# A deeper ring for probabilities, values in fours, and start-up work moved from VectorE to GpSimd

**Profile.** The page is one execution under the profiler, slowest core; times in us unless marked ns, Lnnn a source line. Parts: engine busy times, 40 slices in busy tenths (PEclk is TensorE's granted clock), DMA queues, the critical chain, the costliest instruction groups (busy, mean ns, idle before and its releaser), DMA issues.

```text
span 565.2 us, 11932 instructions
## 1 busy us (share of the span) xinstructions
PE 519.9 (92%) x3738; PEld 317.2 (56%) x3738; DVE 482.7 (85%) x1012; ACT 466.6 (83%) x1082; POOL 306.5 (54%) x419
## 2 busy tenths in 40 slices
PE   0889999999999999999999999999999999989870
PEld 0447888755465555556665666565555555654340
DVE  8988989988999989998889999888898866655794
ACT  3885654888788889897988889998999999989981
POOL 6023477567868578724355666174355734745343
PEclk9989999999999999999999999999999999999996
DMA  8411406404540452563245552438337345432544
GB/s 258 130 42 35 120 2 212 145 2 155 172 146 20 154 168 73 145 214 104 95 151 196 186 188 82 172 121 195 114 122 239 110 156 178 154 137 82 189 142 130
DMA packets 36287, 76.80 MB, mean 136 GB/s; under 512 B 11392, under 2 KB 25728, under 8 KB 32080
## 3 DMA queue, kind: packets, MB, share of 16 engines
q1 hardware_dynamic: 32992, 67.89, 37.2%
q0 software_dynamic: 3232, 8.15, 4.2%
HBM read 53.45 MB, written 25.07 MB: 139 GB/s over the span
## 4 chain that ended last, share of the span: by engine, by line
PE 66%; DVE 13%; ACT 8%; DMA 6%; issue 5%; SPq 0%; POOL 0%; POOLq 0%; ACTq 0%; DVEq 0%
PE ps_m L1253 18%; PE ps_e L1275 16%; PE ps_gu L1330 11%; PE ps_d L1350 8%; DMA we<-scr_w 6%; PE ps_o L1293 5%; ACT prob L845 5%; DVE mx L1083 3%; DVE y_all L1140 3%; PE ps_m L1256 2%; PE ps_gu L1205 2%; PE ps_m L1302 1%; ACT y_all L812 1%; DVE stats L948 1%; PE ps_gu L1217 1%
## 5 line engine op out<-in xcount | busy, mean ns | idle before, releaser
L1083 DVE TENSOR_REDUCE mx<-ps_m 128x1 f32<-128x512 f32 (+3 forms) x640 | 362.9, 605 | 53.6 <-PE ps_m L1256 26.5
L845 ACT ACTIVATE prob<-ps_e 128x512 bf16<-128x512 f32 (+3 forms) x592 | 298.9, 545 | 38.8 <-PE ps_e L1275 33.9
L1253 PE MATMUL ps_m<-k_z,q_st 128*128 128x512 bf16 (+3 forms) x640 | 220.2, 353 | 1.2 <-DVE mx L1083 1.0
L1275 PE MATMUL ps_e<-qte,k_z 128*128 128x512 bf16 (+3 forms) x592 | 196.7, 352 | 2.5 <-ACT prob L845 0.8
L754 POOL TENSOR_TENSOR work<-u_sb,work 128x256 f32<-128x256 f32 x94 | 68.6, 731 | 91.1 <-DVE work L1128 88.9
L1253 PEld LDWEIGHTS ps_m<-k_z,q_st 128*128 128x128 bf16 x640 | 61.4, 96 | 69.6 <-DVE mx L1083 45.6
L1275 PEld LDWEIGHTS ps_e<-qte,k_z 128*128 128x128 bf16 x592 | 56.2, 97 | 63.4 <-ACT prob L845 43.1
L767 POOL TENSOR_TENSOR h_lo<-work,h_hi 128x256 fp32r<-128x256 f32 x63 | 46.4, 738 | 40.1 <-ACT h_hi L881 39.9
L1330 PE MATMUL ps_gu<-x_r,ws_gu 128*128 128x256 f32 x352 | 67.2, 315 | 0.1
L1330 PE MATMUL ps_gu<-x_c,we 128*128 128x256 f32 x276 | 55.9, 317 | 4.1 <-DMA we<-scr_w 3.9
L744 POOL TENSOR_SCALAR_AFFINE_SELECT prob<-prob 128x512 bf16<-128x512 bf16 x64 | 41.1, 645 | 34.1 <-ACT prob L845 33.1
(11 more groups left out here) (139 smaller groups left out, 616.5 us busy)
## 6 DMA issues: line engine op xcount, KB each, us to landing
we<-scr_w SPq DMA_DIRECT2D x23, 1280.0 KB, 5.9
scr_w<-we SPq DMA_DIRECT2D x8, 1280.0 KB, 8.0
land<-in_wex SPq DMA_DIRECT2D x8, 640.0 KB, 5.0
scr_s<-in_blank SPq DMA_DIRECT2D x1, 2967.0 KB, 16.1
land<-scr_s SPq DMA_DIRECT2D x23, 128.0 KB, 3.4
ws_gu<-scr_y SPq DMA_DIRECT2D x10, 256.0 KB, 4.7
x_in<-in_x SPq DMA_DIRECT2D x8, 256.0 KB, 3.9
out<-y_all SPq DMA_DIRECT2D x8, 256.0 KB, 2.2
```

The source lines that it names most:

```text
L845: nc.scalar.activation(prob[:, n % P_RING, off:], e_bank(step)[:, off:], ACT.Exp, scale=SCALE).then_inc(e_exp, 1)
L1083: nc.vector.tensor_reduce(mx[:, i % TPB, h, kb:kb + 1], ps_m[:, slot % M_BANKS, 0:width(i, kb)], AX.X, ALU.max).then_inc(m_free, 1)
L1253: mm = pe.matmul(bank, q_st[:, g % HALF, i * P:(i + 1) * P], k_z[:, g % HALF, h, kb * BLK:kb * BLK + w], start=True, stop=kb < qb)
L1275: mm = pe.matmul(e_bank(step)[:, off:], k_z[:, BLOCKS[b][0] % HALF, h, j * P:(j + 1) * P], qte[:, b % QTE_RING, off:], start=True, stop=True)
```

**Timings so far.**

| what | value |
|---|---|
| time, median of 3 runs (lowest to highest) | 565.93 us (565.09 to 567.58) |
| the profiled execution: its own time, its span | 566.9 us, 565.2 us |
| TensorE matmul busy | 519.9 us, 92% |
| VectorE busy | 482.7 us, 85% |
| ScalarE busy | 466.6 us, 83% |
| GpSimd busy | 306.5 us, 54% |
| row maxima, VectorE, 640 of them | 362.9 us, 605 ns each |
| exponentials, ScalarE, 592 of them | 298.9 us, 545 ns each |
| chain that ended last, by engine | TensorE 66%, VectorE 13%, ScalarE 8%, DMA 6%, issue 5% |
| VectorE busy from 14 to 28 us | 13.07 of 14.00 us |
| GpSimd busy from 14 to 28 us | 0.00 us |
| TensorE busy from 200 to 240 us | 39.78 of 40.00 us |

**Computes.**

```python
xn = layernorm(x)                                # x: 1 x 2048 x 256, bf16
# attention: 16 query heads in 4 groups that share a key/value head, D = 16, rotary, causal
q, k, v = xn @ Wq + bq, xn @ Wk + bk, xn @ Wv + bv
attn = where(causal, rope(q) @ rope(k).T * D ** -0.5, min)
a = softmax(attn) @ v @ Wo
# feed-forward in fp32: 8 experts, the best 2 per token, inner size 176, and a shared expert of 704
y = sum over the 2 of weight * (silu(xn @ w_gate) * (xn @ w_up)) @ w_down
s = (silu(xn @ sw_gate) * (xn @ sw_up)) @ sw_down * sigmoid(xn @ shared_gate_w)
return x + a + y + s
```

**Change tried.** The ring of probabilities keeps 12 places for blocks 0 to 5. From block 6 on it has 28: the 12, and 16 more that lie over tensors no longer needed then (the normalized input and its transpose). The first exponential into the new ring waits for the scatter of the input rows and for the last projection. From block 6 on, values go by four key tiles. The exponentials wait for their place once per key tile instead of once per head. The low parts of the shared expert's weights ("split_low") are made by GpSimd instead of VectorE. GpSimd's eight memsets of the second key half ("zero") become steps of its order, the first of which waits for the last statistics. Buffers of the end (residual, projection, one place of routed rows) move to other tensors. The order strings of all five engines are new.

```diff
+DEEP_FROM, DEEP_RING, DEEP_AT_ONCE = 6, 28, 4
+def at_once(b):
+    return DEEP_AT_ONCE if b >= DEEP_FROM else AT_ONCE
 def pair(b, j):
-    return range(j, j + AT_ONCE)
+    return range(j, j + at_once(b))
+DEEP_TILE = sum(key_tiles(b) for b in range(DEEP_FROM))
+def p_place(tile):
+    return tile % (P_RING // GROUP) if tile < DEEP_TILE else (tile - DEEP_TILE) % (DEEP_RING // GROUP)
+def p_last(tile):
+    return max((m for m in range(tile) if p_place(m) == p_place(tile)), default=None)
...
-        "split_low": ("dve", [("split_low", n) for n in range(PIECES_GU + PIECES_DN)]),
+        "split_low": ("pool", [("split_low", n) for n in range(PIECES_GU + PIECES_DN)]),
+        "zero": ("pool", [("zero", n) for n in range(ZERO_PIECES)]),
...
-        spare = x_in[:, :, :].rearrange("p n c -> p (n c)")
+        spare = k_z[:, 0, :, :].rearrange("p h t -> p (h t)")
...
+        p_places = [flat.rearrange("p (r c) -> p r c", c=BLK) for flat in (
+            prob[:, :, :].rearrange("p r c -> p (r c)"), x_t[:, :, :].rearrange("p k t -> p (k t)"),
+            x_in[:, :, :].rearrange("p n c -> p (n c)")[:, 0:2 * GROUP * BLK])]
...
-            for n in range(ZERO_PIECES):
-                cols = slice(n * T // ZERO_PIECES, (n + 1) * T // ZERO_PIECES)
-                nc.gpsimd.memset(k_z[:, 1, :, cols].bitcast(F32), 0.0).then_inc(s_zero, 1)
...
+                if step[0] == "split_low":
+                    n = step[1]
+                    after(pool, s_split, ("split", n))
+                    nc.gpsimd.tensor_tensor(part(1, n), landing[n], part(0, n).bitcast(F32),
+                                            ALU.subtract).then_inc(s_split_low, 1)
+                if step[0] == "zero":
+                    n = step[1]
+                    if n == 0:
+                        after(pool, s_stats, ("stats", NB - 1))
+                    cols = slice(n * T // ZERO_PIECES, (n + 1) * T // ZERO_PIECES)
+                    nc.gpsimd.memset(k_z[:, 1, :, cols].bitcast(F32), 0.0).then_inc(s_zero, 1)
...
-                    if n >= P_RING:
-                        act.wait_ge(pv_done, (n - P_RING) // GROUP + 1)
-                    nc.scalar.activation(prob[:, n % P_RING, off:], e_bank(step)[:, off:],
+                    if h == 0 and p_last(n // GROUP) is not None:
+                        act.wait_ge(pv_done, p_last(n // GROUP) + 1)
+                    if h == 0 and n // GROUP == DEEP_TILE:
+                        act.wait_ge(s_scatter, 16 * TOP * NT)
+                        after(act, s_proj, ("proj", NB - 1, 2 * KINDS + 1))
+                    nc.scalar.activation(p_tile(b, j)[:, h, off:], e_bank(step)[:, off:],
                                          ACT.Exp, scale=SCALE).then_inc(e_exp, 1)
...
-                if step[0] == "split_low":
-                    n = step[1]
-                    after(dve, s_split, ("split", n))
-                    nc.vector.tensor_tensor(part(1, n), landing[n], part(0, n).bitcast(F32),
-                                            ALU.subtract).then_inc(s_split_low, 1)
```

More of the change, by code:

```diff
@@ L49 @@
 AHEAD = 1
+ZERO_PIECES = 8
 NEG_ROW = D
 KINDS = 3
-ZERO_PIECES = 8
 K_ROT, Q_ROT = 0, 1
@@ L139 @@
     "dve": {"a": "stats", "n": "norm", "x": "store_xt", "v": "vstore", "l": "logit", "b": "gates", "r": "rope",
-        "k": "route", "h": "split_low", "s": "silu", "y": "mix", "z": "resid", "f": "final_dve"},
+        "k": "route", "s": "silu", "y": "mix", "z": "resid", "f": "final_dve"},
     "act": {"a": "root", "b": "sub", "c": "evac", "x": "xround", "t": "tanh_b", "k": "softmax", "h": "split",
@@ L144 @@
     "pool": {"i": "low_e", "c": "causal", "h": "hidden", "l": "low", "t": "scatter", "y": "scatter_y",
-        "m": "mark", "f": "final_pool", "n": "negate"},
[1 row of a table added]
     "sp": {"a": "save", "i": "raw_e", "j": "save_e", "f": "fill", "o": "ones", "q": "load_group",
@@ L150 @@
     "pe":
[L151 to L165, removed]
@@ L166 @@
-        "eedrresvesetsesedessereseveedgeseuseesrsegevesesuesteseseseveesgeuegenuesedeseveesseedrrstvseesodrldrses"
-        "wswsesgugsuestesegugssudseeeeseevdeersesreessveseeseedsesedeeserrveeseseeseseeeveenseeeeesseeveseseeeses"
-        "eeveeseseseesveseeesseeeseevseeeeneeeeveeeeeeeoveeeeeeeloeeeveewwvlowwlww",
-    "dve":
[L170 to L178, removed]
@@ L179 @@
-    "act":
[L180 to L190, removed]
@@ new lines @@
+        "xppppppxppgguuxsspsspsspspsgsusspsspspdgsugsudrpnpxsppserpsdpgsurespssepdspspspdprpspspespspssggusudsrse"
+        "grugssudseesgsrsusdsgrsusgsusdsgrudgnesrsdsusrsgdsgsusresussvgsseusdsrsdsrsgsusegsdseesussdeesresesgsrse"
+        "usesgsedssrdvrsgueesuesdssedesgseegserueurevsdskegeuesdrersegsdkevenreseuesesedseesrevsegeeoeeudgsesesrs"
+        "usvsegseussdssesgsrsesesesdseesvdesuereseresesvsseessesgseesuseesgsesusesdseesvssdesesesrsesgseesrsusesv"
+        "sesedseesgsesuseesdeoveeneseseesrseesvsesgeseseseusesvsesdsesessedesesresesgseesusesvsesgesesrsesesuseds"
@@ new lines @@
+        "esevssreesgseesuseesvsseegsesesesusesersvseesgseseusesedsersesevsesedseeoggeenususeesresedsvsesesesesers"
+        "esevsesedseserssegesesvseseusesesesdesesvseesrseesgoeeunesesvsesegseseusesedsersessesesvseesgsedseseusee"
+        "srsesesvsdseesgsedsesevsesresrseusesedsesedeserstesevseesgseesusesdseerrvendsestsesgsesurssgsesgesusesds"
+        "eesusvedrenesressvsestsesesdsesdesrseseserseesgouneetssvesgeseuseesvsgsuseessdssesdesersrseegseseseusese"
+        "stsesesdsersesegsesgesususedsesrestesesvsesedsrsesedsesresesegeuegneusesvesestedesgeseuseedsrreessegeoes"
@@ new lines @@
+        "eusevsesestsesesedseesgseeueseoeesresesdesrestesevsesgeseusesedseeoeesersesegesesueessvseedsresesgesests"
+        "eseusesedseserseesgesseuesedserseveseoegsesueseveentsesedesesgesusseedsseesresereseesgsesesusesevsestese"
+        "sesesgsdseesuseesdsersrseevenestsgesuseesdseesresesgsesedsersesesuessgeseusetesvsesedsesgesusesersesedse"
+        "stesrsesegseusesevseesdeseseresesegeseueseseesdseressegesesesueseoestesesvsesegseeusegessedesreeuoedenre"
+        "seseveesseetesesesedessevesesgeuedsserseresteoesgeusesevsesdesredssregsesesuesesestseesgeseusesegsuesedg"
@@ new lines @@
+        "esesreseduerevesesdesresestderesesesegegseueuevenetsesegegeuesesuederedserseseseessvdedetrreseseesesesee"
+        "ssgsugusetosegugusdlsreseswwsedessereseeevseeesdseeedserereeeveeneseeeeseeeesseeesseesveseseseesseesesee"
+        "seseeveeeeeneeeeeoeeeeeeeeeveeeeeeeeloewwvlowwlww",
+    "dve":
+        "aanaxarnrxvlnrsmmsmmxmmmrmmmmsmmrvmmsmsnlmrmmrxmmmsmmrvmlrmmrmmbmvmlmmrmsmsmrmmsmmsmmmmsmmmsmmssmmmmbmsm"
+        "mmmmsmmsmmmmmmmsmmmmmsmmmmmmmsmmmsmmkmmmsmmsmmksmsmmkmmsmkmmmmmmskmmmmmmsmmmmmsmmmmmmmmmmkmmmmbsmmmmmmsm"
+        "mmmmmmmmsmmmmmmmmmmmmsmmmmmmmmsmmmmmmmmmmmmmmsmmsmmmmmmmmmmmmmmmmmmmmmmsmmmmmmmsmbmmmmmmmsmmmmmmmmsmmsmm"
+        "mmmmmmmmmmmmmmmmsmmmmmmmmsmmmmmmmmmmmmsmmmmmmmmmmmmmmsmmmmmmmmmmmsmmmmmsmmmmmmmmmmmsmmmmmmmmsmmmmmmmmmsm"
+        "mmmmmmmsmmmmsmmmmmmmmmmmmmmmsmmmmmmsmmmmmmmmmsmmmmmmmmmmmmsmmmmmmmsmmmsmmmmmmmmmmmmsmmsmmmmmmsmmmmmmmmsm"
+        "mmmmmmmmmmmmsmmmmmmmmmsmmmmmmsmmmmmmmmmmmmsmmmmmmmsmmmmmsmmmmmmmmmmmmmmmmmsmmsmmmmmmmmmmmmmmsmmmmmmmsmmm"
+        "mmmmmmmmsmmmsmmmmmmmmmmmsmmmmmsmmmmmmmmmmmmsmmmmmmmmsmmmmmmmmmsmmmmsmmmmmmmmmmmmsmmmmsmmmmmmmmmmmmsmmmmm"
+        "smmmmsmsmmmmmmmmmssmmmmsmsmmmmmmmmmmmmmmsmsmmsmsmmmmmzmmmmmmmmmmmmmmmmmmmmmmyymyyyzyymyyymyyyyyyyyymyyyy"
+        "yzymyzyzyyyzyyzzf",
@@ new lines @@
+    "act":
+        "bahbhhabccchccxchabugugccscchugxcacsxugtugscccscecugecxsccscccceugugesudgeuegssugutgsusgugseieugssugdugs"
+        "uesgeuegeseeeeugeissuegeedsueeuggeeeeeseougugseeseeeugseeeeeeueteegeedeeseeesueeegouegskeeiseeeseeuegeee"
+        "euegteeeeeeuegseeeueeegseeieedeeeeseuesueegeeeeeeeeegeeeeouseegeeeeeeeeeeuieeeeseeseegeueeseegeeeeeueeue"
+        "geieegeseeueeegedeeeeseeugeeeieeeeeeeeeeoeueegseseeeeeeeueseesegeeeeeieeeeueegeeeeeeuegeeseeedeueegeesee"
+        "eseuegeeeseeejeeeeeuesegeeejeeusgedueesgoeueegeedseesejeeeeeeedeugeeejeeusgoeeseuegeeedeeeeeeseueegejees"
+        "eeuguegeesedejeseeeeeeeeuegeduesgeejeseeeeuegeedeeeuseegeeeeejeeoeeeeseeeuegeedejeeseeoeeueegeeeeeeesuee"
+        "goeeseeeedeeuegeeejeeseeeueeegeedeeueegseeeejeseeeeueeeeegeeeeudgeeseeejeseoeeeueegedeeesjeueegeeeseeeee"
+        "euegeeugesdeejeeseeeueegeejeeeuegsedeeeeeeeeeseeeueegeeeeseeeeuegdejeeeseeuegeeeoeeeeeuegedeeeeseeeeesej"
+        "eeoeeuegeedeeeusgeeseejeedeeueegejeeeeusegeueeseegeeuesegdeeseeejeeeeedeeueugegeejeeseesuegeuegeeedsseee"
+        "eeejeeeeeeeoeugugdjseeugugslesewweeeedeseeeeeeeeeeeedeeeeeeeeeeeeeeeeeeeeeeeeeeoeeeeeeeeeeeeeeeeeeeeeeee"
+        "eeeeoeeelewwolwwlww",
@@ L191 @@
     "pool":
[L192 to L195, removed]
+        "qqzqqhqlhqzhlzznlhzhlhzllhclhhzllhhllhnhlhilichlhlhziilhclchllhhilhiiilhlhmlhnlcchclhlcthttllhiltithitit"
@@ L196 @@
+        "httlttltthtchilclnhcictiithlmihltlhiitittlhthtitiliichnctclciithilithlhlntthiiitlihttlthllchcclchlnhlhln"
```

(36 more changed lines are left out.)

**Outcome.** The kernel now needs 0.68% more time.

| | before | after |
|---|---|---|
| time, median of 14 runs each (lowest to highest), us | 566.16 (563.67 to 570.48) | 570.31 (567.48 to 574.33) |
| ratio, with its 95% interval | | 1.0068 (1.0042 to 1.0093) |
| the profiled execution: its own time, its span, us | 566.9, 565.2 | 571.2, 569.5 |

A forecast was written before the change was run, and what follows sets the result against it. It took VectorE's statistics chain at the start, TensorE in the middle and ScalarE late as the bounds. Gains of 2.2 + 1.5 + 1.5, about 5 us, gave 561 us, with 553 to 568 us held for eight in ten.

The forecast's parts named there:

- The 2.2 us at the start: Start, VectorE's chain of statistics and norm: with GpSimd's memsets put behind the statistics, it should lose about 2.2 us.
- "I count 1 to 2 us" of the 5.3 us of subtractions: VectorE's nearly full stretch: six subtractions, 5.3 us, go to idle GpSimd; some was hidden, so 1 to 2 us counts.
- The fours: Middle, TensorE from block 6: 48 pairs become 24 fours; at most 6 us of gaps go, 1 to 2 us counted.
- The way to the other side: Middle: new order, sixteen values matmuls in a row and slower GpSimd pieces starve VectorE's maxima and ScalarE; 570 us; slower 0.17.
- The rival's other ground: Ahead of the shared expert's first hidden tiles: slower GpSimd pieces, part of about 9 us given back; slower at 0.17.
- The ring itself frees little: Middle: ScalarE's exponentials wait 33.9 us for the scores' banks, which stay at two, and hardly for a place.
- late ScalarE stays full: Late: ScalarE is full, 19.04 of 20 us, with the same number of exponentials, so nothing falls there.

**Why the prediction was wrong.**

The prediction was 561 us (553 to 568), from a gain of 2.2 us at the start, 1.5 us for subtractions taken off VectorE and 1.5 us for fewer gaps ahead of the values. The kernel took 570.31 us, 0.7% more than before (1.0042 to 1.0093). The step that failed first of all is that the sum has no term for the new order of the start; besides, none of its three gains reached the end of the kernel.

**The main cause is the new order of the first 80 us; it costs about 3 us.** With the old order put back up to TensorE's 137th step (a step is a letter of its order string, and by this one both orders have done the same steps) and all else as changed, the kernel took 567.75 us (1.0012, 0.9984 to 1.0040). With the new order in those steps alone, on the old ring of 12 and pairs, it took 570.85 us (1.0073, 1.0044 to 1.0102), against 568.59 us in other runs (1.0025, 0.9999 to 1.0052) for the same kernel in the old order. So the new start costs 0.5% whichever rest follows. At that step the changed kernel is 4.1 us behind the one with the old start (81.1 against 77.0 us), 2.9 to 4.0 us in between, and 4.0 us at the end of the span (569.5 against 565.5): what is lost by 81 us is not won back.

What TensorE waits for from 31 to 81 us shows where the time goes (us in total, times, longest). After:

```profile
PEld ps_m L1287 <- DVE mx L1117: 4.7, 11, 0.7
...
PEld ps_o L1220 <- DVE x_in L1003: 1.5, 1, 1.5
```

Before:

```profile
PEld ps_m L1253 <- DVE mx L1083: 1.6, 7, 0.4
```

In the new order TensorE waits 3.1 us longer for the row maxima to free a bank, and 1.5 us for the norm of the fourth token block. These weight-load waits can lie in part under matmuls that still run; their 4.6 us is of the size of the lag behind the kernel before at step 137, 5.0 us (81.1 against 76.1). They are as long with the old rest behind the new start (5.4 and 1.5 us), and short with the new rest behind the old start (1.1 us for the maxima).

The stretch by windows (us, then the busy us of TensorE, its weight loads, VectorE, ScalarE, GpSimd; the granted clock; DMA). After:

```profile
44.00:48.00 4.00, 2.61 (x21) 1.97 (x22) 3.90 (x12) 1.04 (x3) 3.04 (x6) 0.83 0.00 0
48.00:52.00 4.00, 4.00 (x14) 1.74 (x12) 2.34 (x5) 1.66 (x3) 0.12 (x1) 0.50 0.10 33
52.00:56.00 4.00, 3.93 (x22) 2.71 (x22) 3.40 (x6) 2.68 (x6) 1.12 (x1) 0.81 0.10 24
```

Before:

```profile
44.00:48.00 4.00, 3.85 (x37) 3.12 (x36) 3.83 (x11) 1.88 (x5) 0.73 (x1) 1.00 0.19 57
48.00:52.00 4.00, 4.00 (x30) 2.99 (x29) 3.90 (x11) 2.46 (x6) 1.91 (x4) 1.00 0.03 8
52.00:56.00 4.00, 4.00 (x24) 2.19 (x25) 3.46 (x7) 3.04 (x6) 1.90 (x3) 1.00 0.13 37
```

After, VectorE is full from 44 to 48 us and TensorE idles 1.4 us of these four; behind that TensorE's granted clock is at its lower level, 1.2 GHz, for all of 48 to 52 us. There TensorE is "busy" all the time, with 14 matmuls, where it did 30 (of partly other shapes) before. The low clock is the smaller part of the loss at most: with the new start and the old rest the clock of 31 to 81 us is 0.97 (0.93 in the changed kernel), as in the kernel before, but TensorE's 137th step comes only 0.9 us sooner (80.2 against 81.1 us), and the time is 570.85 us all the same.

The events in the kernel after, from its timeline (start, duration, engine, line, work, [idle before]):

```profile
37.60 1.28 ACT L835 ACT_TABLE_LOAD   x1
...
41.75 1.28 ACT L908 ACT_TABLE_LOAD   x1
...
45.15 2.16 DVE L1003 TENSOR_SCALAR x_in<-x_in,rstd 128x256 bf16<-128x256 bf16 x4
...
47.36 0.77 PEld L1220 LDWEIGHTS ps_o<-ident,x_in 128*128 128x128 bf16 x8 [1.48 <-DVE x_in L1003]
```

The kernel before, the same norm and transposition:

```profile
31.46 1.29 DVE L964 TENSOR_SCALAR x_in<-x_in,rstd 128x256 bf16<-128x256 bf16 x4
...
33.50 0.61 PE L1186 MATMUL ps_o<-ident,x_in 128*128 128x128 bf16 x8
```

The new order takes the fourth block's norm at 45.15 us instead of 31.46 us, and its square root between two hyperbolic tangents of the shared expert, with two more table loads of 1.28 us on ScalarE. The Trainium skill, page "ScalarE: Activation LUTs", section "What ACT_TABLE_LOAD costs", gives 1283 ns for such a load, which the trace agrees with, and about as long again for the drain around it, which no run here isolates. With the fourth block's three steps alone put earlier, the two table loads are gone and the clock is 1.00 from 40 to 64 us, but TensorE reaches its 137th step only 0.6 us sooner (80.5 us): it then waits 3.1 us for the norm, and still 5.0 us for the maxima. So in the traces the late block, the table loads and the low clock together are the smaller part, and the placing of the maxima, which no run changed alone, is the suspect for the rest. The times don't settle it: that kernel took 569.28 us (1.0020, 0.9993 to 1.0047), 1.0 us less than the changed kernel, and by the ratios 0.1 to 0.9% less (an estimate from the two intervals), which could be nearly the whole loss.

**The 2.2 us at the start: the mechanism was right, the step from it to the end failed.** The prediction's first step was that the statistics chain should lose about 2.2 us once the memsets are out of its way. It did: the cast takes 0.17 us, and the weight loads of the first transposition end at 11.6 instead of 13.8 us. But by TensorE's 19th step, where both orders have also done the same steps, it is gone (31.1 us after, 30.8 before). With the moves to GpSimd alone, in the old order, that step comes at 32.9 us: later than before.

**"I count 1 to 2 us" of the 5.3 us of subtractions: this step failed; the count should have been nothing.** It took it that GpSimd's new work leaves VectorE alone. The lines of VectorE from 0 to 75 us (out<-in xcount | busy us, mean ns | idle before) say otherwise. After:

```profile
L1049 DVE TENSOR_TENSOR y_all<-y_all 128x1024 bf16<-128x1024 bf16 (+1 forms) x12 | 10.3, 862 | 0.9 <-ACT y_all L851 0.9
L1053 DVE TENSOR_TENSOR o_all<-y_all 128x512 bf16<-128x512 bf16 (+1 forms) x12 | 6.7, 561 | 0.4
L1003 DVE TENSOR_SCALAR x_in<-x_in,rstd 128x256 bf16<-128x256 bf16 x16 | 6.0, 468 | 0.1
L987 DVE BATCH_NORM_STATS2 stats<-x_in 128x6 f32<-128x256 bf16 x16 | 5.5, 409 | 0.0
```

Before:

```profile
L1015 DVE TENSOR_TENSOR y_all<-y_all 128x1024 bf16<-128x1024 bf16 (+1 forms) x12 | 8.2, 680 | 0.5 <-ACT y_all L812 0.5
L1019 DVE TENSOR_TENSOR o_all<-y_all 128x512 bf16<-128x512 bf16 (+1 forms) x12 | 5.1, 423 | 0.4
L964 DVE TENSOR_SCALAR x_in<-x_in,rstd 128x256 bf16<-128x256 bf16 x16 | 3.9, 308 | 0.1
L948 DVE BATCH_NORM_STATS2 stats<-x_in 128x6 f32<-128x256 bf16 x16 | 5.5, 409 | 0.0
```

The rotary products and sums and the norm grew from 17.2 to 23.0 us, by 5.8 us: as much as the subtractions gave back (5.5 us in the trace before). The statistics, with the same work, did not change. With the moves to GpSimd alone, in the old order, the three grew to 22.7 us, and the kernel took 568.59 us (1.0025, 0.9999 to 1.0052), no gain. The Trainium skill, page "SBUF — State Buffer", section "Who interferes with whom", says that a VectorE instruction with two inputs in SBUF contends with a GpSimd instruction that reads SBUF, that one in a two-port mode contends with GpSimd in general, and that the later one stands still; the trace agrees, with 1.85 us instead of 0.68 us for a rotary product issued 0.38 us behind a subtraction. That stretch lies on VectorE, which TensorE waits for in the start.

**The fours: the gaps fell as said, but gave no time.** The prediction counted 1.5 us of gaps ahead of the values. They fell from 14.5 to 11.8 us, by 2.7 us, and ScalarE's waits for scores from 33.9 to 30.2 us. Yet behind the old start, ring, fours and new rest measure 1.0012 where the old rest measures 1.0025, which is no difference that can be told. In the old order ring and fours cost 1.0% (572.62 us; 1.0100, 1.0063 to 1.0138); the new order behind the start wins that back and no more.

**The way to the other side.** The prediction's rival had the right time, 570 us, and the right suspect, the new order; but it put the loss in the middle, with sixteen matmuls in a row that starve VectorE and ScalarE, so that its time came out right is luck. The lag arises before 81 us, ahead of the first group of sixteen, and there TensorE's waits for the maxima grew by 3.1 us. In the middle, from 285 to 500 us, VectorE waits less for the scores of the maxima than before (18.0 against 26.8 us), and with the fours parted in two, their first halves earlier, the kernel took 582.90 us, which is worse. The rival's other ground, slower pieces on GpSimd, is bounded by the moves alone: 0.25%, with an interval that reaches from nothing to 0.5%.

**What held.** The ring itself frees little, and late ScalarE stays full (19.93 of 20 us from 520 to 540 us).

**What to carry to other kernels.**

Work moved from VectorE to an idle GpSimd is not free for VectorE: count the stretch of the VectorE instructions that run beside it (here products, sums and norms); here it equalled the work moved. Where every engine has a fixed order, compare two orders at points where both have done the same work: a lag that arises in the first 80 us can stay unchanged to the end at 570 us. When a change brings a new order along with its mechanism, cross the two in parts; here the order of the first 14% of the span decided, and what the ring and the fours cost in the old order, the new order of the rest won back.

**What was unexpected of the hardware.**

GpSimd's subtraction of 128x704 in fp32 takes 1.67 us where VectorE takes 0.88 us, and it stretched single VectorE instructions by up to 1.2 us (the rotary product 0.68 to 1.85 us, the norm of four pieces 0.88 to 2.10 us). An idle time of 1.4 us in 4 us on TensorE, from 44 to 48 us, was followed by 4 us at a granted clock of 0.50. Sixteen matmuls with the values in a row take TensorE 856 ns on average until its next other weight load, two groups of eight 960 ns in the kernel before and 1,060 ns with the fours parted.
